# A mixture-of-experts layer on one core: the third chunk's down product four steps behind, squares loaded into columns of their own, their low parts on VectorE

**Profiler page.** One profiled execution on the slowest core, in us unless ns is written; L12 is line 12 of the kernel. 1 busy time (PEld: TensorE's weight loads), 2 busy tenths in 40 slices (PEclk: granted clock), 3 DMA queues, 4 the chain that ended last, 5 costly groups with the idle time before them and its releaser, 6 DMA issues.

```text
span 495.7 us, 10114 instructions
## 1 busy us (share of the span) xinstructions
PE 480.8 (97%) x2948; PEld 438.4 (88%) x2949; DVE 352.4 (71%) x853; ACT 270.9 (55%) x593; POOL 273.3 (55%) x312
## 2 busy tenths in 40 slices
PE   8999999999999997998999999999989989999997
PEld 8999888888888896988999999999979979888886
DVE  3778677888886374666776777777775755478896
ACT  3678966656564453655555555565554543444322
POOL 2576539364541634767888777777766754211100
PEclk9999999999999998999999999999998999999999
DMA  8798886563131355656665666666554761499952
GB/s 198 193 272 219 252 271 207 180 166 87 44 85 41 98 140 96 155 128 134 153 154 151 146 151 154 151 155 157 140 138 124 149 124 61 138 380 316 377 179 87
DMA packets 152493, 81.16 MB, mean 164 GB/s; under 512 B 113082, under 2 KB 147396, under 8 KB 152452
## 3 DMA queue, kind: packets, MB, share of 16 engines
q1 hardware_dynamic: 145248, 61.79, 47.0%
q0 software_dynamic: 6816, 18.62, 13.8%
q10 hardware_dynamic: 388, 0.27, 0.3%
HBM read 43.54 MB, written 23.61 MB: 135 GB/s over the span
## 4 chain that ended last, share of the span: by engine, by line
PE 80%; DMA 6%; issue 3%; DVE 3%; POOL 3%; ACT 2%; SPq 1%; ACTq 0%; DVEq 0%; POOLq 0%
PE bank L326 20%; PE bank L327 20%; PE bank L328 20%; PE bank L913 9%; PE bank L915 4%; DMA gw<-g_squares 3%; PE bank L886 2%; DMA pick<-y_rows 1%; SPq L399 1%; POOL y_rows L645 1%; POOL rows L639 1%; DMA g_squares<-sq 1%; DMA y_rows<-y_sb,dst_i 1%; DMA b_row<-in_L_cond_b_base_dram 1%; DVE g L1525 1%
## 5 line engine op out<-in xcount | busy, mean ns | idle before, releaser
L326 PE MATMUL bank<-w_all,rt_h 128*128 x284 | 99.0, 348 | 0.5 <-DVE rt_l L1494 0.5
L327 PE MATMUL bank<-w_all,rt_h 128*128 x284 | 93.1, 328 | 0.0
L328 PE MATMUL bank<-w_all,rt_l 128*128 x284 | 92.8, 327 | 0.0
L913 PE MATMUL bank<-w_all,gt_h 128*128 (+1 forms) x213 | 80.5, 407 | 9.1 <-POOL gt_l L653 9.0
L639 POOL DMA_INDIRECT rows<-x_halves,tok_i x71 | 69.8, 984 | 32.4 <-ACT act L1149 15.3
L645 POOL DMA_INDIRECT y_rows<-y_sb,dst_i x71 | 71.7, 1010 | 25.6 <-issue 18.7
L1530 DVE TENSOR_TENSOR gt_l<-bank,gt_h 128x256 fp32r<-128x256 f32 (+1 forms) x71 | 30.7, 432 | 67.5 <-ACT gt_h L1139 67.5
L1116 ACT CAST gt_h<-bank 128x512 fp32r<-128x512 f32 (+1 forms) x47 | 27.5, 586 | 84.8 <-DVE bank L1441 76.4
L326 PE MATMUL bank<-xs_h,sg_h 128*128 128x512 f32 x176 | 70.3, 400 | 0.0
L327 PE MATMUL bank<-xs_l,sg_h 128*128 128x512 f32 x176 | 68.9, 391 | 0.0
L328 PE MATMUL bank<-xs_h,sg_l 128*128 128x512 f32 x176 | 68.7, 390 | 0.0
(11 more groups left out here) (197 smaller groups left out, 1165.7 us busy)
## 6 DMA issues: line engine op xcount, KB each, us to landing
pick<-y_rows SPq DMA_DIRECT2D x16, 512.0 KB, 8.1
x_halves<-x_half SPq DMA_DIRECT2D x8, 512.0 KB, 3.6
xin<-in_x_dram SPq DMA_DIRECT2D x28, 128.0 KB, 3.1
g_squares<-sq SPq DMA_DIRECT2D x67, 48.0 KB
gw<-g_squares SPq DMA_DIRECT2D x67, 48.0 KB
w_own<-in_L_ffn_w_gate_dram SPq DMA_DIRECT2D x8, 352.0 KB, 4.3
w_own<-in_L_ffn_w_up_dram SPq DMA_DIRECT2D x8, 352.0 KB, 4.7
y_sb<-in_x_dram SPq DMA_DIRECT2D x5, 512.0 KB, 3.4
```

The source lines that it names most:

```text
L326: pe.matmul(o, lh, rh, start=start, stop=False, skip_group_check=skip)
L327: pe.matmul(o, lh, rl, start=False, stop=False, skip_group_check=skip)
L328: return pe.matmul(o, ll, rh, start=False, stop=stop, skip_group_check=skip)
L913: pe.matmul(to[:, 0:2 * D].rearrange("p (h d) -> p h d", h=2), gt_h[par][0:n, cols], both, start=(c == 0), stop=False, skip_group_check=True)
```

**Starting point.**

| | before |
|---|---|
| median of 3 runs | 494.0 us (492.82 to 496.36) |
| the profiled execution | 497.44 us |
| its span, first to last instruction | 495.7 us |
| PE busy | 480.8 us, 97% of the span |
| DVE, ACT, POOL busy | 352.4, 270.9, 273.3 us |
| mean granted TensorE clock | 0.993 of full speed |

**Computes.**

```python
h = x @ W_base.T + b_base + 2.0 * lora(x, cond)      # a linear layer with 8 low-rank adapters of rank 16
scores = softmax(h @ gate_w.T)                       # 8 experts
w, i = top_k(scores, 2); w = w / (w.sum(-1) + 1e-20) * 2.5
y = sum over the two chosen experts e of w_e * ((silu(h @ w_gate[e]) * (h @ w_up[e])) @ w_down[e])   # 352 wide
out = x + y + (silu(h @ sw_gate) * (h @ sw_up)) @ sw_down                                            # shared expert, 704 wide
```

**Patch.**

- `LAG_SQ` becomes 4: PE takes the third chunk of block i-4 in step i. ACT's `rest_high` stays three steps behind (`SPLIT_SQ` = 3). The last of these products, block 66, is taken in step 69 together with block 65. PE keeps one more expert number in a register.
- `gw` moves to columns 256 to 383 of `gt_l`, which are free in the blocks that have squares. The load of block b waits for the low part of block b-2 instead of for PE; ACT's high part waits for PE's product of block b-2.
- `rest_low` goes from POOL's list to DVE's, between `r_low(i+1)` and `e_low(i-1)`.
- SP's order in a step is `store_squares(b)`, `turn_rows(b+4)`, `load_squares(b)`: the store ahead of the turn, the load one step earlier than before.
- `AHEAD` becomes 10, so that POOL's gather keeps its place against the silu. `e_y` is one step later.
- The splitting of block 1's rows starts one unit earlier on ACT and DVE.
- After the expert stage, the starting values of two groups are loaded before the wait for the last scatters, and the loads and DVE's 64 sums are dealt out otherwise over the units; one sum now stands in unit (7, 4), where there was none.

```diff
--- before.py
+++ after.py
@@ -57,12 +57,13 @@
     TURN = 12
     HEAD = 5
     LAG = 2
-    AHEAD = LAG + 7
+    AHEAD = LAG + 8
 
     DIRECT = 4
     NSQ = NBLK - DIRECT
     MAIN_F = FULL * P
-    LAG_SQ = LAG + 1
+    SPLIT_SQ = LAG + 1
+    LAG_SQ = LAG + 2
     NYE = 4
     WARM = 7
 
@@ -137,8 +138,9 @@
                 sq.append(sb(f"sq{i}", [P, P], F32, own))
                 sb(f"pad_gh{i}", [P, GT - MAIN_F - P], F32, own)
             for i in range(2):
-                sb(f"pad_gw{i}", [P, FC * P], F32, own)
+                sb(f"pad_gw{i}", [P, MAIN_F], F32, own)
                 gw.append(sb(f"gw{i}", [P, P], F32, own))
+                sb(f"pad_gl{i}", [P, GT - MAIN_F - P], F32, own)
         gt_h = [sb(f"gt_h{i}", [P, GT], F32R) for i in range(2)]
         gt_l = [sb(f"gt_l{i}", [P, GT], F32R) for i in range(2)]
         with ExitStack() as own:
@@ -405,7 +407,10 @@
             def load_squares(b):
 
                 sp.wait_ge(s_sqst, 16 * (b + 1))
-                sp.wait_ge(s_D, UE + max(b - 1, 0))
+                if b < 2:
+                    sp.wait_ge(s_D, UE)
+                else:
+                    sp.wait_ge(s_gwl, b - 1)
                 sp.dma_start(gw[b % 2][0:REST, :].rearrange("p (q r) -> p q r", q=4),
                              g_dram[b].rearrange("(q p r) -> p q r", q=4, r=32)).then_inc(s_gw[b % 2], 16)
 
@@ -469,22 +474,20 @@
                     load_raw(j + 3, raw)
             for i in range(4):
                 turn_rows(i)
-            turn_rows(4)
-            store_squares(0)
-            store_base(NPG - 1)
-            for i in range(5, NBLK + 2):
-                if i < NBLK:
-                    turn_rows(i)
-                if i - 5 < NSQ:
-                    load_squares(i - 5)
-                if i - 4 < NSQ:
-                    store_squares(i - 4)
-
-
-
-            def load_sums(j):
+            for b in range(NSQ):
+                store_squares(b)
+                if b == 0:
+                    store_base(NPG - 1)
+                turn_rows(b + 4)
+                load_squares(b)
+
+
+
+            def load_start(j):
                 start = base_dram if j < NPG else x_rows
                 sp.dma_start(acc[j][:], start[j * GT:(j + 1) * GT, :].rearrange("(t p) d -> p t d", p=P)).then_inc(s_acc[j], 16)
+
+            def load_picks(j):
                 for c in range(TOPK):
                     r = c * T + j * GT
                     sp.dma_start(pick[c][j][:], y_dram[r:r + GT, :].rearrange("(t p) d -> p t d", p=P)).then_inc(s_acc[j], 16)
@@ -504,19 +507,27 @@
             sp.wait_ge(s_D, UP)
             sp.wait_ge(s_base, 16 * NPG)
             load_raw(NPG + 1, raw_p)
+            load_start(NPG)
+            load_start(0)
             for i in range(4):
                 sp.wait_ge(s_sc[i], 16 * ((NBLK - i + 3) // 4))
-            load_sums(NPG)
-            load_sums(0)
-            load_sums(NPG + 1)
-            load_sums(1)
+            load_picks(NPG)
+            load_picks(0)
+            load_start(1)
+            load_picks(1)
+            load_start(NPG + 1)
+            load_picks(NPG + 1)
             load_raw(NPG + 2, raw_p)
-            load_sums(2)
-            load_sums(NPG + 2)
+            load_start(2)
+            load_picks(2)
+            load_start(3)
+            load_picks(3)
             store_own(NPG)
-            load_sums(3)
+            load_start(NPG + 2)
+            load_picks(NPG + 2)
             store_early(0)
-            load_sums(4)
+            load_start(4)
+            load_picks(4)
             store_early(1)
             store_early(2)
             store_own(NPG + 1)
@@ -648,18 +659,9 @@
             pool.wait_ge(s_routed, 1)
             for i in range(2):
                 pool.wait_ge(s_x1st[i], 16 * (NG // 2))
-            def rest_low(b):
-                pool.wait_ge(s_gwh, b + 1)
-                pool.tensor_tensor(gt_l[b % 2][0:REST, REST_COLS], gw[b % 2][0:REST, :],
-                                   gt_h[b % 2][0:REST, REST_COLS].bitcast(F32), ALU.subtract).then_inc(s_gwl, 1)
-
             for i in range(AHEAD):
-                if i == AHEAD - 1:
-                    rest_low(0)
                 gather(i)
             for i in range(NBLK):
-                if i + 1 < NSQ:
-                    rest_low(i + 1)
                 if i + AHEAD < NBLK:
 
                     pool.wait_ge(s_act, UE + i + AHEAD - 4)
@@ -938,8 +940,11 @@
                 e_next = es[-1] if following is None else expert_of(following)
                 e_turn_g(i - 1)
                 e_up(at % 2, es[-1])
-                if not known(i, LAG_SQ) and squared(i - LAG_SQ):
+                if not known(i, LAG_SQ) and (not isinstance(i, int) or i < NSQ + LAG_SQ - 1):
                     e_down_rest(i - LAG_SQ, at - LAG_SQ, es[-1 - LAG_SQ])
+                if isinstance(i, int) and i == NSQ + LAG_SQ - 2:
+
+                    e_down_rest(NSQ - 1, at - LAG_SQ + 1, es[-LAG_SQ])
                 if not known(i, LAG):
                     e_down(i - LAG, at - LAG, es[-1 - LAG])
                 return es[1:] + [e_next]
@@ -1141,6 +1146,8 @@
             def rest_high(b):
 
                 sc.wait_ge(s_gw[b % 2], 16 * (b // 2 + 1))
+                if b >= 2:
+                    sc.wait_ge(s_D, UE + b - 1)
                 sc.copy(gt_h[b % 2][0:REST, REST_COLS], gw[b % 2][0:REST, :]).then_inc(s_gwh, 1)
 
             def e_silu(i):
@@ -1158,6 +1165,8 @@
             for u in range(1, NPRE):
                 j, c = divmod(u, NC)
                 silu(j, c)
+                if u == NPRE - 1:
+                    r_word_high(1)
                 g_high(j, c)
                 if c in (1, 2) and j + 1 < NPG:
                     split(j + 1, c - 1)
@@ -1169,16 +1178,15 @@
                     r_word_high(0)
                     r_high(0)
 
-            r_word_high(1)
+            r_high(1)
             e_silu(0)
-            r_high(1)
             for i in range(1, NBLK):
                 if i + 1 < NBLK:
                     r_word_high(i + 1)
                 if i + 1 < NBLK:
                     r_high(i + 1)
-                if 0 <= i - LAG_SQ < NSQ:
-                    rest_high(i - LAG_SQ)
+                if 0 <= i - SPLIT_SQ < NSQ:
+                    rest_high(i - SPLIT_SQ)
                 if 8 <= i < 14:
                     k, n = divmod(i - 8, 3)
                     if n < 2:
@@ -1505,6 +1513,8 @@
                 if tiles and 0 < c < SFULL:
                     hots(tiles.pop(0))
                 some(todo if u < RANK_AT else place, early)
+                if u == NPRE - 1:
+                    r_word_low(1)
                 g_low(j, c)
                 if c == 0 and j >= 1:
                     base(j - 1)
@@ -1516,6 +1526,8 @@
                 if u == NPRE - 2:
                     r_word_low(0)
                     r_low(0)
+                if u == NPRE - 1:
+                    r_low(1)
 
             def e_mul(i):
                 v.wait_ge(s_act, UE + i + 1)
@@ -1527,8 +1539,15 @@
             def e_low(i):
                 v.wait_ge(s_gh, UE + i + 1)
                 n = MAIN_F if i < NSQ else FC * P
+                if i >= NSQ:
+                    v.wait_ge(s_gwl, min(i - 1, NSQ))
                 v.tensor_tensor(gt_l[i % 2][:, 0:n], TB[:, 0:n], gt_h[i % 2][:, 0:n].bitcast(F32),
                                 ALU.subtract).then_inc(s_gl, 1)
+
+            def rest_low(b):
+                v.wait_ge(s_gwh, b + 1)
+                v.tensor_tensor(gt_l[b % 2][0:REST, REST_COLS], gw[b % 2][0:REST, :],
+                                gt_h[b % 2][0:REST, REST_COLS].bitcast(F32), ALU.subtract).then_inc(s_gwl, 1)
 
             def squares_of_g(i):
 
@@ -1547,10 +1566,8 @@
                 v.tensor_reduce(y_sb[:, i % 4, :], YE[i % NYE][:, 0:2 * D].rearrange("p (h d) -> p d h", h=2), AX.X, ALU.add).then_inc(s_y, 1)
 
             ys = iter(range(NBLK))
-            r_word_low(1)
             e_mul(0)
             squares_of_g(0)
-            r_low(1)
             base(NPG - 1)
             for i in range(1, NBLK):
                 if i + 1 < NBLK:
@@ -1558,9 +1575,12 @@
                 if i > LAG_SQ:
                     e_y(next(ys))
                 if i == NBLK - 1:
-                    e_y(next(ys))
+                    for _ in range(LAG_SQ - LAG):
+                        e_y(next(ys))
                 if i + 1 < NBLK:
                     r_low(i + 1)
+                if 0 <= i - SPLIT_SQ < NSQ:
+                    rest_low(i - SPLIT_SQ)
                 e_low(i - 1)
                 e_mul(i)
                 if i < NSQ:
@@ -1586,12 +1606,12 @@
...
-            one_at = {(5, 3): (5, 4), (5, 4): (0, 2), (5, 5): (0, 3), (6, 1): (1, 3), (6, 2): (6, 0), (6, 3): (6, 5),
-                      (6, 4): (2, 3), (6, 5): (2, 4), (7, 1): (3, 5), (7, 2): (7, 4), (7, 3): (4, 3)}
+            one_at = {(5, 3): (5, 4), (5, 4): (0, 1), (5, 5): (0, 5), (6, 1): (1, 3), (6, 2): (6, 0), (6, 3): (6, 5),
```

(7 more changed lines are left out.)

**Effect.** New time over old: 0.9753, so faster.

The changed kernel takes 482.32 us (median of 10 runs, 480.19 to 483.54), against 493.82 us for the kernel before (10 runs, 492.07 to 497.24): a ratio of 0.9753, with a 95% interval from 0.9721 to 0.9785. Predicted were 482.5 us and a range of 480.0 to 488.5. The profiled execution took 482.85 us, 14.6 less than the one before, with a span of 481.1 us.

What follows compares the result with a forecast made beforehand. PE was taken as the bound, busy 480.8 of 495.7 us, losing 15.9 to waits, clock falls and refills. On the profiled 497.4: - 15.9 + 1.0 + 0.2 = 482.7; forecast 482.5 us, range 480.0 to 488.5.

Steps and rivals of the forecast that it cites:

- The sum: Whole profiled execution: 497.4 - 15.9 lost on PE + 1.0 left standing + 0.2 at the end = 482.7 us.
- The marks that I had named: Profile signs: clock 1.00, steps 3.23 us, PE busy about 477, DVE up some 20, POOL down 32, waits gone.
- the first load: Start of the expert stage, sharing DMAs with the base's 512 KB store: 0.5 us of excess left standing.
- slow transfers: Single slow transfers elsewhere in the kernel: 0.5 us of loss left standing.
- The end: Last stretch, one more DVE sum ahead of its last parts: costs 0 to 0.3 us, taken as 0.2.
- Block 1's rows: Start of the expert stage: splitting these rows earlier takes away PE's 0.47 us wait.
- Product four steps behind: Expert steps: PE asks for the third chunk 3.23 us later; cost 0, low part gains over 5 us with both moves.
- Early load: SP's steps: store lands in 2.2 us, load goes 2.5 us earlier, leaving ACT 2.3 us to spare.
- Low part on DVE: Expert steps: 67 instructions of 0.30 us, 20 us of DVE time, hidden in idle time; POOL's list 32 us shorter.
- B: Expert steps: slow transfers beat the new lead, a late load holds ACT and its silu; 487.2 us, chance 0.14.
- C: Expert steps: SP becomes the bound, each load waiting for its store, usually 3.0 us; 502.5 us, chance 0.05.
- D: Expert steps: the waits come from DMA or POOL hiccups, not the squares; 490.5 us, chance 0.05.

Runs made afterwards that it cites:

- a_notail: The changed kernel with the old order of loads and sums in the last stretch: 482.29 us, ratio 0.9746.
- a_nolag: The changed kernel with PE taking the third chunk three steps behind again and the gather nine ahead: 482.80 us, ratio 0.9749.
- b_lag: The kernel before with only the third chunk's product moved to four steps behind: 492.12 us, ratio 0.9922.
- a_store2: The changed kernel with each store of squares made twice, the load waiting for both: 484.07 us, ratio 0.9816.
- a_nodve9: The changed kernel with the third chunk's low part back on POOL and the gather nine blocks ahead instead of ten: 483.08 us, ratio 0.9758.
- a_noload: The changed kernel with SP's old order and gw in its old columns, so the load comes a step later: 492.79 us, ratio 0.9937.
- b_load: The kernel before with only gw in columns of its own, store ahead of the turn, load a step earlier: 485.99 us, ratio 0.9792.
- a_low3: The changed kernel with two useless DVE subtractions of 96 x 128 added ahead of each low part: 481.11 us, ratio 0.9716.

**Why the prediction was right, and where it wasn't.**

**The sum.** Predicted on the profiled executions: -15.9 + 1.0 + 0.2 = -14.7; measured -14.6. Its largest term held: 10.7 us lost in 64 steps, 10.6 gained. Reading the loss from PE's own steps, not from the waits, was what made it right: the waits' list had 9.0 and the clock's falls 3. That the whole agrees to 0.1 us is luck, see the small terms below. One step of the way to the median isn't borne out: the time after was to be the same in every run, but the ten runs lie 3.4 us apart (480.19 to 483.54). What differs between them the traces kept don't show.

**The marks that I had named.** The granted clock stays at 1.00, the steps at 3.23, PE's wait for the third chunk and ACT's for `gw` are gone, POOL's busy time falls by 34 us (32 predicted). PE's is 475.2, not 477. DVE's rises by 14 instead of 20 us, since the added instructions overlap with their neighbours.

**Small terms that missed and cancelled.** I left 1.0 us standing for the first load and for slow transfers. In the profiled execution none of it stood: the 64 steps have no excess, and from step 3 to 4 it is 2.85 us, less than a full step. The end cost 0.76 where I had 0.2; a_notail's profile gives 0.6 of it to the new order of loads and sums. Step 69 with two third chunks cost 0.35 where I had 0 ("no matmul is added" is true, but that one is no longer in step 3: it is paid at the end and saved at the start). "Block 1's rows" took 0.47 away and gave 0.34 back at block 2, which I hadn't looked at. So 1.0 us too much in one place was made up by 0.56, 0.35 and 0.34 too little in others.

**"Product four steps behind ... Cost 0."** No cost, true, but the gain that I booked to it ("with the two moves together the low part has over 5 us more") isn't there: a_nolag is as fast as the kernel after. Alone, b_lag gives 4 us, as the wait goes on to ACT's silu. "ACT's part stays where it was" was in my own text, and I didn't follow it to what is queued behind it unless the load is early. This is the step of the prediction that failed; the forecast survived, since the early load was enough.

**Early load.** I gave the store 2.2 us to land. In the 67 blocks of the kernel after, the load follows its store by 1.71 to 3.36 us, median 1.90, eleven above 2.7. Each of these is an upper bound of the landing, so 2.2 was on the safe side in most blocks. The 2.66 us on which I based the other bound was one block's; in the kernel before the load followed by 1.71 to 5.93 us, median 2.69. The spare time at ACT was enough in all 67 steps.

**Low part on DVE.** 67 x 0.28 = 18.7 us, booked at 20, hidden as said. But I called it a gain of POOL's list alone. With the lead of ten blocks that the change also sets, it is needed: left on POOL it closes the ring, +42 us. In my text `AHEAD` appeared only as cover for a stuck gather. That didn't touch the forecast, but of all that the change hangs together with it is the most costly.

I priced a hold of the new instruction by the row of POOL's own low part, which the change takes away. What it can still meet on POOL are eight other subtractions in the expert stage, of 128 x 128 (`xs_l`, at 238.0 to 260.6 us). In the kernel after, none of them meets a low part, and all 67 low parts take 275 to 289 ns, so this trace can't show a contention. a_store2 shifts the low part against them, and two meet one (the first row is the group: least, median and longest duration in ns):

```profile
L1551 DVE TENSOR_TENSOR gt_l<-gw,gt_h x67: 276/282/589, 185.8 to 399.0; 96x128 fp32r<-96x128 f32 x67
...
240.80 0.55 DVE L1551 TENSOR_TENSOR gt_l<-gw,gt_h 96x128 fp32r<-96x128 f32 x1
...
241.16 0.49 POOL L600 TENSOR_TENSOR xs_l<-xs_w,xs_h 128x128 fp32r<-128x128 f32 x1
```

By the Trainium skill (SBUF — State Buffer, "Who interferes with whom") a DVE instruction with two SBUF inputs contends with a POOL instruction that reads SBUF. The trace of a_store2 agrees: the two take 548 and 551 ns where the median is 282. In a_nodve9 the rows' low part, also with two inputs in SBUF, takes 514 to 580 ns beside five of the eight, where its median is 414. Not every meeting shows it: in the kernel before, 32 of the rows' low parts overlap with POOL's low part and take 406 to 421. So the instruction that was moved can be held, by up to 0.3 us in these meetings, within the 0.47 that I had allowed; the change avoids it by where the two happen to fall.

**Rivals.** B (a late load holds ACT with the silu) is a real mechanism, and b_lag and a_noload show it at 5.7 and 6.7 us of PE's waits; the early load is what excludes it. C (SP as the bound) needed a usual store of 3.0 us; the median bound is 1.90, and the eleven loads later than 2.7 us behind their store made none of the 64 steps longer than 3.23; by the lists, rows are turned steps ahead. Even with every store doubled (a_store2) SP doesn't bind. D (another cause) falls with b_load.

**What to carry to other kernels.**

A lag helps only if every taker on the way moves: when the last reader of a late transfer is put off, look at what is queued behind the readers in the middle. Two cures of one wait don't add up, so test each alone and each taken out; here one was worth about 4 us alone and nothing in company. Before a lead is made longer, write down the round through all in-order queues (frees, load, turn, gather, and what stands behind the gather) and count how many blocks it covers: one block fewer in the round turned 0.976 into 1.060 here.

**What was not expected of the hardware.**

Small DVE instructions overlap: 96 x 64 shows 221 ns each and starts every 135 ns. The 134 added in a_low3 used up 38.9 - 12.1 = 26.8 us of idle time, 0.20 each, at durations of 286 ns. By the Trainium skill (Vector Engine (DVE) Microarchitecture Reference, "Measured stream behaviour on trn2") an instruction costs 1.04 ns a column and some 75 ns, an estimate of 0.14 us for 64 columns and 0.21 for 128; the trace agrees. So a price for work that is added to a full DVE comes from start to start, not from the duration.

A store of 48 KB from SBUF to HBM had landed within 1.73 us of its issue in the step shown above (298.33 - 296.60), in a stretch with the DMAs busy for 0.62 of their time on average. That is less than the estimate of 2.1 us that the prediction worked out for the other descriptor path.
